# A routed feed-forward layer: scattering the expert blocks straight into the output, and a down product with a wait for each half

**Profile.** How to read it: one execution, slowest core, us unless ns; L and a number is a source line. 1 busy time by engine, 2 the same in 40 slices (tenths; PEclk the granted TensorE clock), 3 DMA queues, 4 the chain that set the end, 5 groups by cost and what they waited for, 6 DMA issues and landing times.

```text
span 1369.5 us, 18056 instructions
## 1 busy us (share of the span) xinstructions
PE 1310.8 (96%) x6012; PEld 1080.9 (79%) x6012; DVE 878.5 (64%) x1211; ACT 682.4 (50%) x939; POOL 387.7 (28%) x316
## 2 busy tenths in 40 slices
PE   6999999999999999999998998987999999999995
PEld 5888888888878888888886776776888888888884
DVE  5544444444585444444437847877999999999992
ACT  3333333333334333333326837733787777877772
POOL 2222222222244222222223728611122222222210
PEclk9999999999999999999999999976999999999998
DMA  7222222232213222222300000531446931566312
GB/s 265 103 102 92 92 92 92 98 111 97 92 62 117 98 92 92 92 92 104 107 35 1 1 1 0 187 137 32 139 127 202 307 103 31 185 201 202 84 22 77
DMA packets 51256, 142.57 MB, mean 104 GB/s; under 512 B 4576, under 2 KB 5088, under 8 KB 51168
## 3 DMA queue, kind: packets, MB, share of 16 engines
q1 hardware_dynamic: 45968, 129.53, 26.6%
q0 software_dynamic: 5232, 12.32, 4.7%
HBM read 225.72 MB, written 12.58 MB: 174 GB/s over the span
## 4 chain that ended last, share of the span: by engine, by line
PE 87%; DVE 7%; issue 2%; ACT 2%; DMA 1%; POOLq 0%; POOL 0%; SPq 0%; ACTq 0%; DVEq 0%
PE bank L1314 27%; PE bank L1315 27%; PE bank L1316 27%; PE bank L1322 4%; DVE activated L1071 1%; DVE probT_lo L1078 1%; ACT prob L731 1%; PE bank L1446 1%; DVE stats_b L833 1%; DVE q_o L1011 1%; PE bank L1548 1%; ACT probT_hi L725 0%; PE bank L1447 0%; DMA acc_rows<-x_res,to_row 0%; DVE xn L852 0%
## 5 line engine op out<-in xcount | busy, mean ns | idle before, releaser
L461 POOL TENSOR_TENSOR ctxN_lo<-ctxN_raw,ctxN_hi 128x512 fp32r<-128x512 f32 x128 | 165.7, 1295 | 502.6 <-DVE ctxN_hi L902 502.6
L908 DVE TENSOR_TENSOR hid<-bank,activated 128x512 f32<-128x512 f32 x128 | 88.4, 691 | 278.9 <-ACT activated L610 278.9
L610 ACT ACTIVATE activated<-bank 128x512 f32<-128x512 f32 x128 | 76.6, 598 | 355.1 <-PE bank L1316 355.1
L1314 PE MATMUL bank<-xT_hi,ctxT_lo 128*128 128x512 f32 x512 | 200.4, 391 | 4.3 <-DVE ctxT_lo L895 4.3
L1314 PE MATMUL bank<-ctxN_hi,hidT_lo 128*128 128x512 f32 x512 | 199.9, 390 | 1.0 <-POOL ctxN_lo L461 0.9
L1315 PE MATMUL bank<-xT_lo,ctxT_hi 128*128 128x512 f32 x512 | 199.6, 390 | 0.0
L1316 PE MATMUL bank<-xT_hi,ctxT_hi 128*128 128x512 f32 x512 | 199.6, 390 | 0.0
L1315 PE MATMUL bank<-ctxN_lo,hidT_hi 128*128 128x512 f32 x512 | 199.5, 390 | 0.0
L1316 PE MATMUL bank<-ctxN_hi,hidT_hi 128*128 128x512 f32 x512 | 199.5, 390 | 0.0
L994 DVE TENSOR_TENSOR gu_lo<-raw,gu_hi 128x2048 fp32r<-128x2048 f32 x69 | 156.1, 2289 | 9.6 <-ACT gu_hi L668 6.0
L1314 PE MATMUL bank<-gu_hi,xT_lo 128*128 128x512 f32 x376 | 150.4, 400 | 5.4 <-issue 2.3
(11 more groups left out here) (222 smaller groups left out, 2397.1 us busy)
## 6 DMA issues: line engine op xcount, KB each, us to landing
raw<-in_gate_up SPq DMA_DIRECT2D x69, 1024.0 KB
ctxT_raw<-in_ctx_turned SPq DMA_DIRECT2D x64, 512.0 KB, 3.9
ctxN_raw<-in_ctx_rows SPq DMA_DIRECT2D x64, 512.0 KB, 4.7
wo_raw<-in_gate_up SPq DMA_DIRECT2D x23, 1024.0 KB
xn<-in_down SPq DMA_DIRECT2D x23, 1024.0 KB
x_res<-in_down SPq DMA_DIRECT2D x23, 1024.0 KB
acc_rows<-x_res SPq DMA_DIRECT2D x9, 256.0 KB, 2.2
xn_rows<-xn SPq DMA_DIRECT2D x8, 256.0 KB, 2.0
```

What stands on the lines that cost most here:

```text
L461: nc.gpsimd.tensor_tensor(ctxN_lo[:, k % 2, :], ctxN_raw[:, (k // 2) % 2, k % 2, :], f32(ctxN_hi[:, k % 2, :]), ALU.subtract).then_inc(ctx ...
L610: nc.scalar.activation(activated[:, k % 2, :], X1[k % 2][:, :], ACT.Gelu_apprx_tanh).then_inc(gelu_done, 1)
L908: V.tensor_tensor(hid[:, k % 2, :], X1[k % 2][:, :], activated[:, k % 2, :], ALU.mult).then_inc(hid_done, 1)
L1314: nc.tensor.matmul(out_ap, l_lo, r_hi, start=start and i == 0, stop=False)
```

**Timings so far.**

| quantity | before |
|---|---|
| median of 3 runs | 1369.21 us (1369.15 to 1369.5) |
| the profiled execution's own time | 1371.38 us |
| its span | 1369.5 us |
| PE busy | 1310.8 us, 96% |
| DVE, ACT, POOL busy | 64%, 50%, 28% |
| share of PE in the chain that ended last | 87% |
| DMA in the last five of 40 slices of the span | 201, 202, 84, 22, 77 GB/s |

**Reference program.**

```python
x = x + xattn(layernorm(x), ctx)        # gelu(xn @ ctx.T) * (xn @ ctx.T) @ ctx, 8192 rows of context
x = x + attn(layernorm(x))              # 8 heads of 64, one key and value head
xn = layernorm(x)                       # the experts:
logits = xn @ router_w.T                # top two of E = 8, each with its weight
for e in range(E):
    h = silu(xn @ w_gate[e].T) * (xn @ w_up[e].T)
    out = out + dense_w[:, e:e+1] * (h @ w_down[e].T)
return x + out                          # 1024 x 512, float32
```

**Change tried.** The residual is stored into the output itself, and the blocks are added there. `acc_rows` with its spare rows, the store into the spare rows and the copy at the end are gone. The padding keeps its targets of 1,024 and above, which a bound of T - 1 on the indirect DMA leaves out. The down product is made of two calls of `product` that accumulate in the same bank, and the wait for the second half's hidden rows stands between them.

```diff
-        acc_rows = nc.dram_tensor("acc_rows", (T + P, D), F32)
-        acc_tiles = acc_rows.ap().rearrange("(t p) d -> t p d", p=P)
+        out_rows = out.rearrange("b s d -> (b s) d")
+        out_tiles = out_rows.rearrange("(t p) d -> t p d", p=P)
...
                 sp.wait_ge(self_added, t + 1)
-                sp.dma_start(acc_tiles[t], x_res[:, t, :]).then_inc(x_stored[t // TB], 16)
-                if t == 0:
-                    sp.dma_start(acc_tiles[NT], x_res[:, t, :]).then_inc(x_stored[0], 16)
+                sp.dma_start(out_tiles[t], x_res[:, t, :]).then_inc(x_stored[t // TB], 16)
...
             sp.wait_ge(added, 16 * STEPS)
-            out_rows = out.rearrange("b s d -> (b s) d").rearrange("(a r) d -> a (r d)", a=P)
-            acc_flat = acc_rows.ap()[0:T, :].rearrange("(a r) d -> a (r d)", a=P)
-            sp.dma_start(out_rows, acc_flat).then_inc(stored, 16)
-            sp.wait_ge(stored, 16)
...
-            pool.wait_ge(x_stored[0], 16 * (TB + 1))
+            pool.wait_ge(x_stored[0], 16 * TB)
...
                 nc.gpsimd.indirect_dma_start(
-                    out=acc_rows.ap(), out_offset=bass.IndirectOffsetOnAxis(ap=to_row[:, s:s + 1], axis=0),
-                    in_=y_blk[s % 2], in_offset=None, compute_op=ALU.add).then_inc(added, 16)
+                    out=out_rows, out_offset=bass.IndirectOffsetOnAxis(ap=to_row[:, s:s + 1], axis=0),
+                    in_=y_blk[s % 2], in_offset=None, bounds_check=T - 1, oob_is_err=False,
+                    compute_op=ALU.add).then_inc(added, 16)
...
             def down(s):
                 pe.wait_ge(split_lo_done, number_of(s, CHUNKS - 1) + 1)
                 pe.wait_ge(hT_lo_done[0], s + 1)
-                pe.wait_ge(hT_lo_done[1], s + 1)
                 if s >= 1:
                     pe.wait_ge(y_ready, s)
...
-                product(DOWN_OUT[:, :],
-                        [((hT_hi[c // 4][s % 2][:, tile_cols(c % 4)], hT_lo[c // 4][s % 2][:, tile_cols(c % 4)]), weights(c))
-                         for c in range(NF)]).then_inc(down_done, 1)
+                for half in range(2):
+                    if half == 1:
+                        pe.wait_ge(hT_lo_done[1], s + 1)
+                    last = product(DOWN_OUT[:, :],
+                                   [((hT_hi[half][s % 2][:, tile_cols(c)], hT_lo[half][s % 2][:, tile_cols(c)]), weights(4 * half + c))
+                                    for c in range(4)], start=half == 0, stop=half == 1)
+                last.then_inc(down_done, 1)
```

More of the change, by code:

```diff
@@ L268, in build @@
         down_done, y_ready, added = sem("down_done"), sem("y_ready"), sem("added")
-        stored = sem("stored")
         def f32(ap):
```

**Forecast.** TensorE was taken to bound the kernel almost throughout, with a serial chain in the last 14 us. Savings of 8.6 (copy), 1.3 (divided wait) and 0.7 us (bounded scatter) made 10.6, giving 1358.6 us, range 1356.6 to 1360.6.

**Outcome.** Change in run time: -0.59%.

| quantity | before | after |
|---|---|---|
| median of 7 runs each | 1371.12 us (1369.15 to 1373.71) | 1363.23 us (1360.59 to 1365.26) |
| ratio, 95% interval | | 0.9941 (0.9928 to 0.9953) |
| span of the profiled execution | 1369.5 us | 1358.9 us |

The kernel became 0.6% faster, 1371.12 - 1363.23 = 7.9 us by the medians. Four further runs of the kernel before, 1371.12 to 1373.71 us, all lay above the three that stood ahead of the prediction.

A forecast was written before the change was run, and what follows sets the result against it.

The forecast's parts named there:

- the copy stands alone behind everything: End of the kernel: the output copy, issued at 1360.52 us, runs behind all else; removing it saves 8.6 us.
- the divided wait acts once: Last down product only: its first half can begin before the second half's rows are ready, saving 1.3 us.
- An empty last scatter landing 2.0 us sooner: Last scatter, probably padding alone: moving none of its rows, it would land up to 2 us of its 4.7 sooner.
- the wait for the last scatter is then the last one: End of the program: with the copy removed, only the last scatter's landing is waited for, so 8.6 us come off.
- what the bounded scatter gains: Scatter at the end: 0.7 us saved, the middle of an uncertain term.
- some tenths: Last scatter: a bound tested row by row could cost some tenths of a us back.
- the steps at no change: Earlier steps: Pool idles 314.1 us before its 23 scatters, so a somewhat slower scatter costs nothing there.

**Why the prediction was wrong, and where it was right.**

**The main cause of the gain.** The kernel became 7.9 us faster, 1371.12 to 1363.23 us, because the end of the program no longer waits for a copy of the whole output: from the start of the last eviction (ScalarE taking the last down product out of TensorE's bank) to the end it took 14.63 us before and takes 7.20 now. Another 1.3 us come from the last down product, which no longer waits for the second half of its rows; 0.8 us were lost in the steps ahead of it.

**Right: the direction and the place.** The prediction said that the copy stands alone behind everything, and that the divided wait acts once, at the last down product. The divided wait alone shortened the last step from 7.88 to 6.56 us, 1.3 us as forecast. An empty last scatter landing 2.0 us sooner was forecast as well, and measured: 2.7 instead of 4.7 us.

**Wrong, first: "the wait for the last scatter is then the last one".** The sum took all of the copy's 8.6 us and left 0.4 us between the last landing and the end, as it was behind the copy; 3.0 us were measured. GpSimd ends its program with a drain, and this now ends last: SyncE, which waits for the landing, is done at 1356.0 us, the drain at 1358.6, the program at 1358.9. In the kernel before the drain ran until 1362.5 us under the copy's cover. The copy taken away by itself brought 6.8 us, not 8.6. Leaving out the last scatter of the changed kernel, and with it the late drain, cut the tail (the time from the start of the last eviction to the end) from 7.20 to 0.96 us; making GpSimd wait for the landing first moved the drain with it, tail 8.45 us. The trace of the kernel before held this: its closing line showed the drain, 6.87 us from 1355.6 us on, and the chain of work that ended last closes there with GpSimd's line and not with the copy (start us, us, what):

```profile
1355.60 1.78 POOLq L68
```

From the drain's end, 1362.5 us, and the 0.3 us that lie behind it in the changed kernel, the copy's worth comes out as 1369.5 - 1362.8 = 6.7 us. The prediction went by the last scatter, the copy and the waits, and by no instruction that closes an engine's program.

**Wrong, second: what the bounded scatter gains.** The prediction counted 0.7 us, up to 2 for a sooner landing less "some tenths" for the bound. The 0.6 us that came out, 7.83 - 7.20 between the tails of the kernel without the copy and of the changed one, are near it by luck, for they came about in another way. The 2.0 us at the landing count for nothing while the drain ends later; the drain itself ended 1.2 us sooner behind a scatter that moves no row. And setting up the bound took 0.5 us ahead of the last scatter: with the bound set once in a register, 0.96 us lay between eviction and scatter instead of 1.46.

**Wrong, third: a term that was not there.** The 20 steps ahead of the end became 0.04 us longer each, 17.69 to 17.73 us, 0.8 us in all; the prediction put the steps at no change. This belongs to no part of the change by what it does: the kernel before with a needless memset put far ahead had steps of 17.73 us too, and the changed kernel without its last scatter had 17.69. Why is open.

**Wrong, fourth: the time that the sum started from.** The forecast subtracted 10.6 us from 1369.21 us. The four later runs of the kernel before took 1371.12 to 1373.71 us, and the median of all seven is 1371.12: 1.9 us of the miss of 4.6 us. The other 2.7 us are the gain, 7.9 instead of 10.6 us: 1.8 for the copy, 0.1 for the bounded scatter, 0.8 for the steps. The two profiled spans, 1369.5 and 1358.9 us, differ by the forecast 10.6 us, but by accident: 2.6 us of that lie ahead of the first step, where the execution before had three short dips of TensorE's granted clock (from 2.4 to 1.2 GHz) and the one after had one. The rest, 8.0 us, is the change and the steps: -7.4 at the end, -1.3 at the last product, +0.8 in the steps.

The range, 1356.6 to 1360.6 us, was thus too narrow on two counts: the seven runs of one kernel spread over 4.6 us, and it held no doubt about what ends a program once its last transfer is gone. Either mistake alone would have missed it: the right gain from the first start is 1361.3 us, the forecast gain from the right start 1360.5 with a range up to 1362.5, and 1363.23 was measured.

**What to carry to other kernels.**

Before a last transfer is taken off the end, look in the trace at when every engine closes, not only at what ends last: the gain is bounded by the next engine to close, here GpSimd, whose drain ended 3.9 us behind an empty last scatter and 5.1 us behind one that moves its rows. So let GpSimd finish early. In this case the last block was padding alone; with its scatter put under a condition that GpSimd reads ahead of time (and the bound kept in a register) the tail fell from 7.20 to 0.95 us, and the kernel took 1355.56 us instead of 1363.23. Where the last block holds real rows, this gains nothing. A microsecond forecast for a kernel of 1,400 us needs the parts measured stretch by stretch: what lies ahead of the steps took 972.6 to 977.3 us, and that went with the dips of the granted clock and not with the kernel.

**What was not expected of the hardware.**

- After an empty last scatter GpSimd's closing drain takes 3.9 us from GpSimd's last work on, even when that indirect DMA has already landed (3898 ns, begun after the landing). Behind the start of a last scatter that moves 128 rows of 2 KB it ends after 6.4 to 6.9 us (five executions), behind one that moves none after 5.4 to 5.5 (seven).
- An indirect DMA whose rows all lie beyond its bound still puts 144 small packets on the queue and lands after 2.7 us.
- The first scatter occupied GpSimd for 8.0 to 8.6 us in seven of the 13 profiled executions and for 2.0 to 2.6 us in six, later ones mostly for 1.6 to 2.1. The bound has no part in it: the kernel before with the divided wait, without a bound, had 8.59 us, and the bound alone 2.02. The 29 us that it had waited for its data show that this lay off the critical path.
- The steps, which TensorE bounds, were 17.69 us in five profiled executions (the kernel before twice, without the copy, without the last scatter, with that scatter under a condition) and 17.73 us in the eight others, the same length throughout an execution. What decides it is open.
